# The masks of a turn's three streams in one transfer: an edge-attention layer over 3,125 nodes

## The edit

The three transfers of a turn's masks, one a stream to 40 partitions each, become one to all 120 partitions. Its source is a pattern of three dimensions: three rows that are 66 apart, each repeated 40 times, 1,282 values. The bytes, the slots and the wait ahead of the transfer are the same. The semaphore of a slot counts 16 for a turn in place of 48.

```diff
@@ load_masks (SyncE)
                 if i >= MR:
                     e.wait_ge(full_sum, TOTAL[i - MR])
-                for g in range(G):
-                    q = STREAM * g + i
-                    e.dma_start(mk[g * R * H:(g + 1) * R * H, i % MR, :, :].rearrange("p e k -> p (e k)"),
-                                MT[q:q + 1, :].partition_broadcast(R * H)).then_inc(mask_in[i % MR], 16)
+                e.dma_start(mk[:, i % MR, :, :].rearrange("p e k -> p (e k)"),
+                            MT[i:i + 2 * STREAM + 1:STREAM, None, :].broadcast_to([G, R * H, 2 * MROW])).then_inc(
+                                mask_in[i % MR], 16)
@@ put_masks (ScalarE)
-                e.wait_ge(mask_in[i % MR], 48 * (i // MR + 1))
+                e.wait_ge(mask_in[i % MR], 16 * (i // MR + 1))
@@ forward (VectorE)
-                e.wait_ge(mask_in[i % MR], 48 * (i // MR + 1))
+                e.wait_ge(mask_in[i % MR], 16 * (i // MR + 1))
                 if i == LASTW:
-                    e.wait_ge(mask_in[(i + 1) % MR], 48 * ((i + 1) // MR + 1))
+                    e.wait_ge(mask_in[(i + 1) % MR], 16 * ((i + 1) // MR + 1))
```

## What the kernel has to compute

```python
# N = 3125 nodes, E = 100000 edges sorted by dst, R = 5 edge types, 8 heads of 16
edge_index = jnp.stack([src, dst])
for r in range(R):
    mask = edge_types == r
    q = einsum('eh,khd->ekd', x[dst], W_Q[r]); k = einsum(..., x[src], W_K[r]); v = einsum(..., x[src], W_V[r])
    logits = (q * k).sum(-1) / scale + attn_bias[r]
    masked_logits = where(mask, logits, NEG)
    max_v = maximum(segment_max(masked_logits, dst), NEG)
    exp_l = where(mask, exp(masked_logits - max_v[dst]), 0)
    attn = exp_l / (segment_sum(exp_l, dst)[dst] + 1e-12)
    out = out + segment_sum(attn[:, :, None] * v, dst)
out = out.reshape(n, HIDDEN) @ out_proj_w.T + out_proj_b
y = layernorm(out + x) * ln_gamma + ln_beta
return layernorm(x + y)
```

## The kernel as it stood

| what | value |
|---|---|
| time, median of three runs | 1108.77 us (1108.49 to 1108.86) |
| the profiled execution, and its span | 1109.43 us, 1107.7 us |
| busy: DVE, PE, POOL, ACT | 980.8, 949.2, 761.9, 518.8 us |
| DVE waits for gathers (`DVE pool L1298 <- DMA ring<-KVtab,kvi`) | 31.8 us in 26 waits |
| mask transfers, first and last queued | 201, at 64.8 and 1056.9 us |
| busy share of the 16 DMA engines, 60 to 70 us, 70 to 80 us, 300 to 500 us | 0.82, 0.81, 0.61 |
| last gather starts | 1049.21 us |

### Its profile

One profiled execution on the slowest core, in us unless ns is written; L12 is line 12 of the kernel. 1 busy time (PEld: TensorE's weight loads), 2 busy tenths in 40 slices (PEclk: granted clock), 3 DMA queues, 4 the chain that ended last, 5 costly groups with the idle time before them and its releaser, 6 DMA issues.

```text
span 1107.7 us, 17147 instructions
## 1 busy us (share of the span) xinstructions
PE 949.2 (86%) x4312; PEld 862.2 (78%) x4312; DVE 980.8 (89%) x1834; ACT 518.8 (47%) x960; POOL 761.9 (69%) x859
## 2 busy tenths in 40 slices
PE   9946589898998889897898898997899969999786
PEld 4525488798988778887797787896789868988786
DVE  2625889989989998999999999999999899999996
ACT  4734445454444445444555444545544444444422
POOL 1047777777777777777777777777777777777750
PEclk9976556555555666565656655657655555555555
DMA  8986666665566665656666656666655556555500
GB/s 328 378 274 201 172 191 196 182 182 166 172 176 185 184 179 174 171 172 174 189 180 186 179 165 169 194 185 183 169 165 166 166 156 183 168 163 163 163 12 14
DMA packets 121370, 198.63 MB, mean 179 GB/s; under 512 B 22846, under 2 KB 79547, under 8 KB 121167
## 3 DMA queue, kind: packets, MB, share of 16 engines
q0 software_dynamic: 37632, 102.81, 32.6%
q1 hardware_dynamic: 79602, 85.54, 25.3%
q10 hardware_dynamic: 4032, 9.13, 2.2%
HBM read 170.49 MB, written 26.89 MB: 178 GB/s over the span
## 4 chain that ended last, share of the span: by engine, by line
DVE 45%; issue 24%; DMA 12%; PE 11%; POOL 4%; DVEq 3%; SPq 1%; ACT 0%; ACTq 0%; POOLq 0%
DMA ring<-KVtab,kvi 9%; DVE pool L1375 7%; DVE LT L1312 7%; DVE pool L1404 6%; DVE av L665 4%; POOL ring L1687 4%; DVE pool L1276 4%; DVE pool L1298 3%; PE pp L1850 3%; PE pp L567 3%; DVE Tt L1288 3%; DVE Yt L1361 2%; DVE ohn L645 2%; DVE Mt L1390 2%; PE pp L1794 2%
## 5 line engine op out<-in xcount | busy, mean ns | idle before, releaser
L1687 POOL DMA_INDIRECT ring<-KVtab,kvi x784 | 744.0, 949 | 302.5 <-issue 229.7
L1794 PE MATMUL pp<-qwin,pool 128*128 128x128 f32 x1568 | 366.7, 409 | 36.7 <-DVE pool L1298 20.1
L1794 PEld LDWEIGHTS pp<-qwin,pool 128*128 128x128 f32 x1568 | 328.5, 307 | 56.2 <-issue 44.5
L1850 PEld LDWEIGHTS pp<-ohn,av 128*128 128x128 f32 x1464 | 303.3, 311 | 9.8 <-DVE av L665 9.7
L1850 PE MATMUL pp<-ohn,av 128*128 128x32 f32 x1464 | 297.8, 372 | 7.9 <-DVE av L665 7.9
L1833 PEld LDWEIGHTS pp<-sel,pool 120*128 120x128 f32 (+1 forms) x536 | 128.7, 324 | 72.7 <-issue 72.6
L1298 DVE TENSOR_TENSOR pool<-pp,ring 128x512 f32<-128x512 f32 x196 | 133.4, 680 | 54.2 <-DMA ring<-KVtab,kvi 31.8
L1833 PE MATMUL pp<-sel,pool 120*128 120x24 f32 (+1 forms) x536 | 132.9, 397 | 53.7 <-DVE av L665 53.5
L881 ACT ACTIVATE pool<-rkb,npid 128x512 bf16<-128x512 bf16 x196 | 139.7, 713 | 57.3 <-DMA rkb<-Ktab 55.1
L908 ACT ACTIVATE Et<-pool 120x512 f32<-120x512 f32 (+1 forms) x66 | 41.6, 630 | 242.7 <-DVE pool L1276 242.7
L885 ACT ACTIVATE pool<-pool,one 128x512 f32<-128x512 bf16 x196 | 141.4, 722 | 6.4
(11 more groups left out here) (128 smaller groups left out, 740.8 us busy)
## 6 DMA issues: line engine op xcount, KB each, us to landing
rkb<-Ktab SPq DMA_DIRECT2D x196, 128.0 KB
mk<-Mtab SPq DMA_DIRECT2D x201, 100.2 KB
KVtab<-pool SPq DMA_DIRECT2D x25, 640.0 KB, 5.5
ring<-KVtab,kvi POOLq DMA_INDIRECT x784
qwin<-Qfast SPq DMA_DIRECT2D x196, 64.0 KB
Qfast<-pool ACTq DMA_DIRECT2D x21, 320.0 KB, 3.0
xs<-in_x_b SPq DMA_DIRECT2D x5, 320.0 KB, 4.7
out<-hb SPq DMA_DIRECT2D x24, 64.0 KB, 2.7
```

The costliest lines, as they stand in the source:

```text
L1687: e.indirect_dma_start(kv[:, home(m), j, :], None, KV, bass.IndirectOffsetOnAxis(kvi[:, 4 * q + j:4 * q + j + 1], 0)).then_inc(kv_in[m % 6 ...
L1794: last = e.matmul(pp[2 + m % 2][:, j * C:(j + 1) * C], ohr[:, m % OR, j * C:(j + 1) * C], qwin[:, m % 3, :], start=True, stop=True)
L1850: last = e.matmul(sums_at(f)[:, 0:n], weighed_at(f)[:, j, :], hot_at(f)[:, j, 0:n], start=(j == 0), stop=(j == 3))
```

## Measured

The edit cost 3.9% of the run time.

| | before | after |
|---|---|---|
| time, median of ten runs each | 1109.16 us (1108.49 to 1110.51) | 1152.32 us (1147.27 to 1159.34) |
| ratio after/before, 95% interval | | 1.0392 (1.0367 to 1.0417) |
| span of the profiled execution | 1107.7 us | 1153.1 us |
| DVE, PE, ACT busy | 980.8, 949.2, 518.8 us | 983.3, 972.0, 514.7 us |
| ScalarE's wait for the destination numbers ("keys", `ACT pool L881` / `L880` `<- DMA rkb<-Ktab`) | 55.1 us in 47 waits | 340.6 us in 67 waits |

The kernel is slower by 43 us. VectorE and ScalarE are busy for nearly as long as before, and the average load of the DMA engines hardly moved. TensorE runs the same 4312 matmuls and is busy for 22.8 us more, at a mean granted clock of 0.578 in place of 0.595; it holds 7% of the chain that ended last, where it held 11% before, so little of the loss can lie there, though no run takes the two apart.

A forecast was written before the change was run, and what follows sets the result against it. The prediction took GpSimd's stream of gathers to bound the kernel, with nothing gained in the steady part and 1 to 2 us at the start: 1108.8 - 1.5 = 1107.3 us, range 1105.7 to 1110.0 us.

The forecast's parts named there:

- What the kernel is paced by: Whole kernel: GpSimd's 784 gathers, 0.95 us each with 0.30 us gaps, pace it, practically without a wait from 82.7 to 1050 us.
- The steady part: Turns after the start: one transfer in place of three frees only SyncE's mostly idle queue; no gain expected.
- The start: First nine mask transfers: three take 1.25 us in place of 3.75, stores queued 2.5 us earlier, 1 to 2 us arrive.
- The same bytes ahead of the stores: At the start: DMA engines 0.82 busy with unchanged bytes, so part of the 2.5 us turns into longer flight.
- the forecast gain: From the start: 1.5 us off the end, 1108.8 to 1107.3 us.
- GpSimd's 2.33 us wait: At the start: GpSimd's one long wait, ended by the query matmul; the most GpSimd can gain.
- this shifts the whole stream: After the start: what arrives there shifts the whole gather stream and so nearly all of the end.
- The other side: Uneven source or burst lands gathers, windows later: 0.1 us in each of 64 turns, about 1114 us; slower by over 0.2%: 0.13.
- The second half of the same rival: Ahead of keys and query windows: a 300 KB burst delays gathers and windows; about 1114 us, slower by over 0.2%: 0.13.

## Review

### Why the prediction was wrong

- **What the kernel is paced by: right for the kernel before.** GpSimd's stream of gathers, from the 13th at 82.7 us to the last at 1049.2 us, sets the time. Every kernel tried that lost nothing in the steady part kept these 966 to 968 us. Two of them took longer by about what their 13th gather was late: 1114.5 us with a gather 4.9 us late (one transfer from a pattern of six rows), 1119.5 us with one 10.3 us late (three transfers from patterns of four rows). The third, with the masks queued by ScalarE, was 9.1 us late there and 14.1 us slower; 3.7 us of it came after the last gather, and why was not tried.
- **The steady part, where the prediction said "I expect nothing there": the step that failed.** It rested on two observations that hold, that no engine waits for masks and that SyncE's queue is mostly idle, and looked only at the masks and at SyncE. The merged transfer is spread over 3 DMA engines in place of 10 for each of the three old ones, so each of these three carries 40 mask packets a turn in place of 12. The keys of the next quads (the destination numbers from which ScalarE makes the one-hot matrix for the queries) are queued right behind it and stand behind those packets. As SyncE queues the masks only after the last scan of a turn, a long flight of the keys also holds up the scans of the next turn, and through them the next masks and keys. ScalarE's wait for keys rose from 55.1 to 340.6 us. Most of that used up time that ScalarE had spent waiting for VectorE (242.7 us before, 25.1 us after); the rest reached GpSimd, whose waits for the query matmul after the start rose from 4.9 to 37.8 us. The gathers from the 13th to the last took 996.2 us in place of 966.5.
- **The main cause, shown from both sides: the merged transfer runs on three DMA engines, and the keys behind it in SyncE's queue land late.** With the same single transfer of the same bytes, but a source pattern that begins with 15 rows in place of 3, the kernel took 1108.1 us in place of 1152.3. With the merged transfer left on three engines but queued by ScalarE from the fourth turn on, so that no keys stand behind it, the gathers took 966.9 us and ScalarE's wait for keys fell to 38.1 us. The flight of the keys, from queueing to landing, had a median of 3.9 us in the first of these and of 4.3 us in the second, against 8.6 us with the change in the steady part and the start as before. The second edit also takes SyncE's wait for a turn's last scan from ahead of the keys; the first leaves it there, and the loss is gone all the same. That the keys share the very three engines of the masks is inferred, not shown.
- **The number of engines is read from packet counts.** No view shows a single DMA engine. Merging took 79602 - 77793 = 1809 packets from SyncE's queue, and 201 x 10 - 67 x 3 = 1809: one small packet a transfer for each engine that takes part. Patterns that begin with 6 and with 15 rows added 67 x 3 and 67 x 12. With the merged transfers in ScalarE's queue, that queue grew by 7872 packets, 64 transfers of 120 rows and 3 small packets. The Trainium skill, page "DMA: Bandwidth & Descriptors", section "Why a DMA increments its semaphore by 16 and not by 1", says that the spread is the largest number up to 16 that divides the slowest dimension of both patterns, dimensions of size 1 left out, and that each engine that takes part posts its own completion. By that rule 40 partitions go over 10 engines, and 120 partitions from a pattern of 3 rows over 3; the packet counts of all these runs agree.
- **The start: wrong in sign.** The forecast was that three transfers of 0.42 us let the first query stores go 2.5 us earlier, so that 1 to 2 us arrive. One merged transfer took SyncE 0.73 us, and behind three of them SyncE was held up, so the stores were queued 4.3 us later and not 2.5 us earlier. From there to the first query window 14.4 us passed in place of 8.8. The window was queued at 88.28 us in place of 78.46, and the 13th gather started 9.9 us late. "The same bytes ahead of the stores" was true and did not help: the mean load of the DMA engines from 60 to 70 us was even lower, 0.68 in place of 0.82. Undoing the merge for the first three turns alone gave 1145.0 us, 7.3 us less than the change.
- **What the forecast gain is worth where the spread is kept.** With 15 engines the query window was queued 3.25 us earlier than before (75.21 us) and GpSimd's 2.33 us wait was gone; the 13th gather started at 81.26 us, 1.5 us earlier. But the forecast that this shifts the whole stream was not borne out in that execution: its last gather started at 1049.07 us, 0.1 us earlier than before, as a gather took 951 ns in place of 949. The ratio was 0.9989 with an interval of 0.9976 to 1.0002, so a gain of the forecast 1.5 us is possible and not shown.
- **The other side: the right mechanism at a fraction of its size.** The prediction named a source laid out unevenly over the DMA engines, priced it at 0.1 us a turn on top of the forecast 1107.3 us, so with the gain at the start kept, about 1114 us, and gave slower a chance of 0.13. Measured were 29.8 us over 64 turns, 0.47 us a turn, 9.9 us at the start, and 5.7 us by which VectorE fell further behind the gathers. The price was a guess, not worked out from any row; the dimension that it hangs on could be read in the diff. The second half of the same rival, a burst of 300 KB as such, is not the cause: the burst was the same in the kernel that took 1108.1 us.

### What to carry to other kernels

When transfers are merged, look at the first dimension of the new pattern on both sides before counting what queueing saves: a merged pattern that begins with a small number puts the whole transfer on few DMA engines, here on three, and the average DMA load on the page of the profile does not show it. Then ask what stands behind it in the same queue, since that is what becomes late, and how much time the engine that needs it has to spare: waits of 230.8 us in all were free here, and by the sums of the waits they fitted into the 242.7 us that ScalarE had to spare. Where the pattern can't begin with a larger number, several transfers that spread well, as in the kernel before, are the better ones (1109.2 against 1152.3 us here). Moving the narrow one to a queue with nothing urgent in it, with the start left as it was, gave 1123.7 us; with the start repaired as well it was not run.

### What the runs showed of the hardware

- The cost in the steady part is not in proportion to the packets on an engine. With 20 mask packets a turn on each of six engines the keys were waited for 103.8 us in all, with 30 on each of four engines, in three transfers, 230.8 us, and neither added anything between the 13th and the last gather; with 40 on each of three the wait was 340.6 us and 29.8 us were added. What ScalarE had left to wait for VectorE fell from 242.7 us before to 200.0, 79.6 and 25.1 us in these three. Where between 30 and 40 the loss begins was not measured, and it will differ in a kernel with other time to spare.
- The same masks on the same number of engines, queued by ScalarE in place of SyncE, left the keys on time: 38.1 us of waiting in all, 22.8 of them in one wait, less than the 55.1 us before. The Trainium skill, page "Trainium Kernel Development and Optimization", section "Key Constraints", says that queueing from several engines only saves the sequencer's issue time. With transfers this narrow the runs show more, and the measurement decides: 1123.7 us in place of 1152.3, with SyncE's wait for a turn's last scan moved along with the masks.
- A narrow transfer holds up the engine that queues behind it: two transfers that took SyncE 1.06 us to hand over at the start before took 6.57 us behind three mask transfers on three engines, and 1.90 us behind the same three on 15.
- SyncE's time for one mask transfer depends on the pattern: a median of 0.327 us for 40 partitions of one row, 0.732 us for three rows of 40, 0.756 us for six rows of 20 and 0.876 us for 15 rows of eight. Three small ones cost 1.0 us, so merging saves SyncE about 0.3 us a turn.
- Times spread more after the change: ten runs lay between 1147.27 and 1159.34 us, those of before, of the same number, between 1108.49 and 1110.51 us.
